# Local attention: mask added in halves of the array, two VectorE pairs merged, one PSUM tensor, steps in another order

**Profiler page.** How to read it: one execution, slowest core, us unless ns; L and a number is a source line. 1 busy time by engine, 2 the same in 40 slices (tenths; PEclk the granted TensorE clock), 3 DMA queues, 4 the chain that set the end, 5 groups by cost and what they waited for, 6 DMA issues and landing times.

```text
span 373.7 us, 9769 instructions; the slowest of 8 cores (369.8 to 373.7 us)
## 1 busy us (share of the span) xinstructions
PE 342.0 (92%) x3198; PEld 265.8 (71%) x3198; DVE 267.6 (72%) x752; ACT 289.8 (78%) x816; POOL 227.7 (61%) x302
## 2 busy tenths in 40 slices
PE   8967999999999999988988989999899999996885
PEld 8635666777777777665756768777777877775785
DVE  4576675666666666676688989898889988885242
ACT  2495888888888878875468879898989989897641
POOL 1459344384564544556988788688676886882301
PEclk9998999999999999999999999999999999999899
DMA  4994400000000060010111020211112111211000
GB/s 79 210 238 105 121 1 3 1 2 2 1 2 3 0 191 15 3 57 10 36 36 38 2 59 0 48 41 31 40 22 44 38 29 37 44 32 44 14 16 14
DMA packets 24476, 15.93 MB, mean 43 GB/s; under 512 B 13087, under 2 KB 21611, under 8 KB 24427
## 3 DMA queue, kind: packets, MB, share of 16 engines
q1 hardware_dynamic: 24251, 15.25, 17.2%
q10 hardware_dynamic: 176, 0.07, 0.1%
HBM read 9.13 MB, written 0.55 MB: 26 GB/s over the span
## 4 chain that ended last, share of the span: by engine, by line
PE 53%; POOL 12%; ACT 10%; issue 9%; DMA 7%; DVE 5%; SPq 3%; ACTq 0%; DVEq 0%; POOLq 0%
PE bank L825 9%; PE bank L803 8%; PE bank L781 7%; POOL f_rn L1219 5%; ACT f_L L1368 4%; DMA f_rows<-bias_rows 4%; POOL f_causal_L L1199 3%; PE bank L849 3%; PE bank L696 2%; PE bank L698 2%; PE bank L697 2%; PE bank L1889 2%; PE bank L1857 2%; DMA f_hs<-xf 2%; PE bank L1807 2%
## 5 line engine op out<-in xcount | busy, mean ns | idle before, releaser
L365 POOL TENSOR_SCALAR f_causal_L<-f_causal_L,rinv 128x128 f32<-128x128 f32 (+3 forms) x128 | 66.2, 539 | 59.4 <-DVE rinv L644 59.4
L461 ACT ACTIVATE f_causal_L<-f_causal_L,nmax 128x256 f32<-128x256 f32 (+3 forms) x128 | 71.5, 562 | 16.2 <-DVE nmax L629 16.2
L629 DVE CUSTOM_DVE_ANT_0 f_causal_L<-bank,f_rows 128x256 f32<-128x256 f32 (+3 forms) x128 | 58.3, 480 | 18.4 <-PE bank L781 16.2
L1368 ACT ACTIVATE f_L<-bank,f_nmax,f_rn 128x128 f32<-128x128 f32 x128 | 57.1, 472 | 0.3
L803 PE MATMUL bank<-ident,f_causal_L 128*128 128x128 f32 x320 | 46.9, 280 | 3.9 <-issue 1.8
L1199 POOL TENSOR_TENSOR f_causal_L<-f_rows 128x256 f32<-128x256 f32 x64 | 48.7, 785 | 1.7 <-DVE f_rows L1484 0.7
L803 PEld LDWEIGHTS bank<-ident,f_causal_L 128*128 128x128 f32 x320 | 37.7, 144 | 15.0 <-issue 7.8
L1219 POOL TENSOR_TENSOR f_rn<-f_ssq,f_mhalf 128x16 f32<-128x16 f32 x16 | 46.6, 2915 | 1.1 <-DVE f_ssq L1537 0.6
L825 PE MATMUL bank<-causal_PT,v 128*64 128x512 f32 (+3 forms) x256 | 38.0, 439 | 0.4 <-DVE f_acc L672 0.4
L1226 POOL TENSOR_TENSOR f_L<-f_L,f_rinv 128x512 f32<-128x512 f32 x16 | 16.6, 1040 | 25.5 <-DVE f_rinv L1569 25.5
L246 ACT ACTIVATE causal_PT<-bank 128x512 f32<-128x512 f32 x48 | 28.4, 591 | 4.1 <-PE bank L803 4.1
(11 more groups left out here) (176 smaller groups left out, 928.6 us busy)
## 6 DMA issues: line engine op xcount, KB each, us to landing
f_causal_L<-f_causal_L SPq DMA_DIRECT2D x28, 128.0 KB, 2.3
f_rows<-bias_rows SPq DMA_DIRECT2D x3, 512.0 KB, 13.5
f_w_raw<-in_L_ffn_wqkv SPq DMA_DIRECT2D x1, 768.0 KB, 5.5
f_rows<-in_L_ffn_wqkv SPq DMA_DIRECT2D x1, 768.0 KB, 7.7
f_w<-in_L_ffn_w SPq DMA_DIRECT2D x2, 341.0 KB
f_acc<-in_L_attn_x SPq DMA_DIRECT2D x2, 256.0 KB, 8.2
f_rows<-bias_rows SPq DMA_DIRECT2D x2, 256.0 KB, 8.0
f_causal_L<-in_L_attn_Wv SPq DMA_DIRECT2D x2, 256.0 KB, 8.3
```

The lines of the kernel that those rows point to most:

```text
L365: nc.gpsimd.tensor_scalar(t, t, rinv[:, h % RING, a, i:i + 1], 1.0, ALU.mult, ALU.mult).then_inc(s_N, 1)
L461: nc.scalar.activation(t, t, ACT.Exp, bias=nmax[:, ep % RING, a, i:i + 1], scale=-1.0, accum_out=rsum[:, ep % RING, a, i:i + 1]).then_inc( ...
L629: nc.vector.tensor_tensor_reduce(out=L[:, p % RING, a, LOFF[i]:LOFF[i] + (i + 1) * P], in0=ps_s[a][i], in1=bias_tab[:, 2 * p + a, T - (i + ...
L1368: nc.scalar.activation(L[:, r, a, k, :], ps_s[a][:, k * P:k * P + P], ACT.Exp, bias=nmax[:, r, a, k:k + 1], scale=rn[:, r, 2 * k + a:2 * k ...
```

**Timings so far.**

- time, median of 3 runs: 375.89 us (375.82 to 377.24)
- profiled execution: its time, span of its slowest core: 375.55 us, 373.7 us
- spans of the 8 cores: 369.8 to 373.7 us
- granted TensorE clock, by core: 0.984 to 0.989
- busy, share of the span: TensorE 342.0 us (92%), ScalarE 289.8 (78%), VectorE 267.6 (72%), GpSimd 227.7 (61%)
- chain that ended last, by engine: TensorE 53%, GpSimd 12%, ScalarE 10%, issue 9%, DMA 7%, VectorE 5%

**Reference program.**

```python
xn = layernorm(x)                        # x: (16, 512, 128)
x + causal_attention(xn) + transformer(xn)

# causal_attention: 16 heads of 64, scores + relative bias, all 512 keys, softmax, @ Wo + bo
# transformer, 2 layers, 8 heads of 64, windows of 64:
h = shift_token(x)                       # second half of the channels comes from the row before
q, k, v = split(h @ wqkv)                # 128 -> 3 * 512
q, k = l2norm(q) * qs, l2norm(k) * ks
q, k = rotary_xpos(q, k)                 # q*cos*scale + rotate_half(q)*sin*scale, k with 1/scale
sim  = 8 * q @ [k of the window before, k of this window].T
sim  = where((i < j) | (i > j + 64) | (j == -1), -max, sim)
x = x + (softmax(sim) @ v) @ wo
h = layernorm(shift_token(x)) * g + b
a, g = split(h @ w1 + b1)                # hidden 341
x = x + (a * gelu(g)) @ w2 + b2
```

**Patch.** The mask of the local attention is put into PSUM by one product per half of the heads. Except for the first tile of a batch, each of the two products now uses 64 of the 128 rows of the array, one the upper and one the lower, with two 64-wide identities side by side as the other operand. The two rotary products of q (and of k) become one VectorE instruction over both tables, and the row maxima of the two score banks become one instruction over both; for that, the 8 PSUM banks are one tensor. The buffer for building the masks now lies in `hs`. The step lists of all five engines are put in another order, and more transformer steps are made in the causal drain.

```diff
+            row = slice(DH * a, DH * a + DH) if t > 0 else slice(0, P)
+            same = w["two_ident_r"][row].rearrange("p r q -> p (r q)") if t > 0 else ident_r[:]
-            nc.tensor.matmul(ps_s[a][:]..., ident_r[:], mask[:, min(t, 1), :].unsqueeze(1).to_broadcast([P, FC, P]),
-                             start=True, stop=False, skip_group_check=True)
+            nc.tensor.matmul(ps_s[a][:]..., same,
+                             mask[row, min(t, 1), :].unsqueeze(1).to_broadcast([row.stop - row.start, FC, P]),
+                             start=True, stop=False, skip_group_check=True)
...
+    nc.gpsimd.tensor_tensor(w["two_ident_r"][:], c["ident"][:, 0:WIN].unsqueeze(1).to_broadcast([P, 2, WIN]),
+                            c["ident"][:, WIN:P].unsqueeze(1).to_broadcast([P, 2, WIN]), ALU.add)
...
-        for n in range(2):
-            last = nc.vector.tensor_tensor(ab[:, r, k, n, :]..., src[:]...,
-                                           w["tab"][l][:, g % TT, 2 * k + n, :].unsqueeze(1)..., ALU.mult)
+        nc.vector.tensor_tensor(ab[:, r, k]..., src[:]....unsqueeze(1).to_broadcast([P, 2, FH, DH]),
+                                w["tab"][l][:, g % TT, 2 * k:2 * k + 2, :].unsqueeze(2)..., ALU.mult)
...
-            nc.vector.tensor_reduce(rmax[:, a, :], ps_s[a][:]..., AX.X, ALU.max)       # for each a
+        nc.vector.tensor_reduce(rmax[:]..., c["both_scores"].rearrange("p (x j) -> p x j", j=P), AX.X, ALU.max)
...
-             "bank": [ctx.enter_context(nc.psum_tensor(f"bank{i}", [P, 512], F32)) for i in range(8)]}
+             "banks": ctx.enter_context(nc.psum_tensor("banks", [P, 8, 512], F32))}
+        c["bank"] = [c["banks"][:, n, :] for n in range(8)]
+        c["both_scores"] = c["banks"][:, 4:6, :].rearrange("p b q -> p (b q)")
```

In the causal drain TensorE now also makes project_k(1), input_T(2), scores(0), project_q(2), project_v(1) and q_T(1). On GpSimd the four steps prepare_attention(1, n), which scale layer 1's tables, and prepare_mlp(l, n), which split the MLP's weights, moved:

```diff
# GpSimd, run(): slots of the steps
-  prepare_attention(1, n): n = 0 at s 0, 1 at 1, 2 at 6, 3 at 7;   prepare_mlp: (0,0) 7, (0,1) 7, (1,0) 13, (1,1) 14
+  prepare_attention(1, n): n = 0 at s 1, 1 at 2, 2 at 9, 3 at 11;  prepare_mlp: (0,0) 9, (0,1) 9, (1,0) 12, (1,1) 13
```

More of the change, by code:

```diff
@@ L341, in local @@
                     rotate_q(0)
+                    norms(0)
                     rotate_k(0)
-                    norms(0)
             scale_of(0)
@@ L415, in value_out @@
                 nc.scalar.activation(v[:, t, half * 512:half * 512 + 512], src[:], ACT.Copy).then_inc(s_Ve, 1)
-            run, (input_high, k_T_out, square_k, square_q) = transformer_scalar(nc, act, c, w)
+            run, (input_high, k_T_out, q_T_out, square_k, square_q) = transformer_scalar(nc, act, c, w)
             def local(b, p, place):
@@ L427, in local @@
                     square_k(0)
+                elif here == (0, 7):
+                    input_high(1)
                 elif here == (1, 3):
-                    input_high(1)
+                    square_q(1)
+                    square_k(1)
+                elif here == (1, 5):
+                    k_T_out(0)
                 elif here == (1, 7):
-                    square_q(1)
+                    q_T_out(0)
                 elif here == (3, 8):
-                    square_k(1)
-                    k_T_out(0)
+                    input_high(2)
+                    square_q(2)
             weight_high(0, 0)
@@ L561, in low @@
                                         ALU.subtract).then_inc(s_low, 1)
-            run, (clip, input_low, normalise_k, rotary_products_k, rotary_products_q, sum_k, sum_q, values_out) = transformer_vector(nc, dve, c, w)
+            run, (clip, input_low, inverse_even, maxima, normalise_k, probs_odd, rotary_products_k, rotary_products_q, sum_k, sum_q, values_out) = transformer_vector(nc, dve, c, w)
             def local(b, p, place):
@@ L573, in local @@
                     sum_q(0)
-                    rotary_products_k(0)
                     sum_k(0)
                     clip(0)
+                    rotary_products_k(0)
+                    input_low(1)
                 elif here == (1, 3):
-                    input_low(1)
+                    values_out(0)
                 elif here == (1, 5):
-                    values_out(0)
+                    normalise_k(0)
+                    rotary_products_q(1)
                 elif here == (2, 5):
-                    rotary_products_q(1)
-                    normalise_k(0)
                     sum_q(1)
+                    sum_k(1)
+                    clip(1)
+                    rotary_products_k(1)
+                    input_low(2)
+                    maxima(0)
+                    rotary_products_q(2)
                 elif here == (3, 5):
-                    sum_k(1)
-                    rotary_products_k(1)
+                    normalise_k(1)
+                    values_out(1)
                 elif here == (3, 7):
-                    clip(1)
+                    probs_odd(0)
+                    inverse_even(0)
             nc.vector.memset(ext[:, P + NREL:EXT], NEG).then_inc(s_ext, 2)
@@ L719, in values_of @@
                         (wv_hi[:, col], wv_lo[:, col])).then_inc(s_V, 1)
-            run, (input_T, k_T, project_k, project_q, project_v, q_T) = transformer_tensor(nc, pe, c, w)
+            run, (input_T, k_T, project_k, project_q, project_v, q_T, scores) = transformer_tensor(nc, pe, c, w)
             pe.wait_ge(s_id, 1)
@@ L726, in local @@
                 here = (p, place) if b == B else None
-                if here == (0, 2):
+                if here == (0, 1):
                     input_T(0)
+                elif here == (0, 2):
                     project_q(0)
@@ L731, in local @@
                     project_k(0)
+                elif here == (1, 0):
+                    input_T(1)
                 elif here == (1, 2):
-                    input_T(1)
                     project_v(0)
+                elif here == (1, 3):
+                    q_T(0)
+                    project_q(1)
                 elif here == (1, 5):
-                    project_q(1)
+                    project_k(1)
+                elif here == (1, 7):
+                    k_T(0)
                 elif here == (2, 4):
-                    project_k(1)
+                    input_T(2)
+                    scores(0)
+                    project_q(2)
                 elif here == (3, 4):
-                    q_T(0)
-                    k_T(0)
+                    project_v(1)
+                elif here == (3, 8):
+                    q_T(1)
             def keep_busy(n):
@@ L1025, in build_masks @@
 def build_masks(nc, pool, c, w):
-    s_prep, bands = w["s_prep"], w["bands"]
+    s_prep, bands = w["s_prep"], c["hs"][:, 0:3, :]
     nc.gpsimd.memset(w["next_row"][:], 0.0).then_inc(w["s_next_row"], 1)
@@ L1032, in build_masks @@
     nc.gpsimd.memset(w["mhalf"][:], -0.5).then_inc(s_prep, 1)
-    nc.gpsimd.memset(c["hs"][:], 0.0).then_inc(w["s_hs_zero"], 1)
     nc.gpsimd.tensor_copy(w["ident_r"][:], c["ident"][:]).then_inc(s_prep, 1)
-    nc.gpsimd.memset(bands[:], 0.0).then_inc(s_prep, 1)
-    pool.wait_ge(s_prep, 3)
+    nc.gpsimd.memset(bands, 0.0).then_inc(s_prep, 1)
+    nc.gpsimd.tensor_tensor(w["two_ident_r"][:], c["ident"][:, 0:WIN].unsqueeze(1).to_broadcast([P, 2, WIN]),
+                            c["ident"][:, WIN:P].unsqueeze(1).to_broadcast([P, 2, WIN]), ALU.add).then_inc(s_prep, 1)
+    pool.wait_ge(s_prep, 4)
     nc.gpsimd.affine_select(out=bands[:, 0:2, :], in_=bands[:, 0:2, :], compare_op=ALU.is_ge, fill=NEG, base=0,
@@ L1046, in build_masks @@
                             pattern=[[-1, P]], channel_multiplier=1).then_inc(s_prep, 1)
-    pool.wait_ge(s_prep, 7)
+    pool.wait_ge(s_prep, 8)
     nc.gpsimd.memset(bands[:, 0, 0:WIN], NEG).then_inc(s_prep, 1)
-    pool.wait_ge(s_prep, 8)
+    pool.wait_ge(s_prep, 9)
     nc.gpsimd.tensor_copy(w["mask"][0:WIN], bands[0:WIN, 0:2, :]).then_inc(s_prep, 1)
     nc.gpsimd.tensor_copy(w["mask"][WIN:P], bands[WIN:P, 2:3, :].to_broadcast([WIN, 2, P])).then_inc(s_prep, 1)
-    pool.wait_ge(s_prep, 10)
+    pool.wait_ge(s_prep, 11)
+    nc.gpsimd.memset(c["hs"][:], 0.0).then_inc(w["s_hs_zero"], 1)
 LAST = DEPTH * 4 - 1
@@ L1170, in transformer_sync @@
     for s in range(SLOTS):
[L1171 to L1175, removed]
+        mlp_row(pair(s - 5))
         mlp_load(pair(s - 4))
+        shifted_0(tile(s + 1, 1))
+        shifted_1(tile(s - 1, 0))
+        shifted_0(tile(s + 2, 0))
+        store(pair(s - 5))
         values_before(tile(s - 3, 1))
-        shifted_0(tile(s, 1))
-        mlp_row(pair(s - 4))
+        values_before(tile(s - 2, 0))
+        shifted_1(tile(s - 1, 1))
     sp.wait_ge(w["s_stored"], 16 * PAIRS)
@@ L1268, in run @@
         for s in range(SLOTS):
-            rotate_q(tile(s - 9, 0))
+            rotate_q(tile(s - 9, 1))
+            if s == 5:
+                fill(2)
+            rotate_k(tile(s - 9, 1))
+            low(pair(s - 11))
+            if s == 1:
+                fill(1)
+            norms(tile(s - 9, 1))
+            if s == 9:
+                prepare_mlp(nc, pool, w, 0, 0)
```

(125 more changed lines are left out.)

2 lines of the change are left out of this document (1 added, 1 removed).

**Forecast.** The prediction took TensorE's own work and a few waits to set the end: 375.9 us less 2.8 (mask), 2 (waits) and 2 (ramp) gave 369.1, stated as 369.0 us, range 362.5 to 376.0.

**Outcome.** The kernel needs nearly the same time, 0.47% less.

The changed kernel took 374.05 us (median of 19 runs) beside 375.89 us of the kernel before (median of 19). The ratio is 0.9953, 95% interval 0.9936 to 0.9971: 1.8 us less, 1.1 to 2.4. Ratios and intervals leave out the executions of a slower state (one of the 19 of each kernel here), so they can differ a little from the quotient of two medians. The profiled execution took 372.91 us, span 371.1 us on its slowest core, core 5; the eight spans are 367.9 to 371.1 us.

The account below looks back on a forecast made before the run.

Parts of the forecast that it names:

- So the end moves with TensorE's own work and these few waits: From 190 to 345 us: TensorE is full, its named waits small (2.7, 2.1 and 2.0 us), so removing its work shortens the time.
- The mask in halves: In 12 of 16 tiles: two half-array mask products overlap, about 0.24 instead of 0.47 us, saving 2.8 us.
- The merged VectorE instructions: On VectorE: 48 fixed starts of some 0.06 us dropped, counted as nothing because VectorE doesn't end last.
- The other lists: Before input_T: second() stands eight steps ahead instead of six, so most of the 2.1 us shifted-row wait goes; 2 us counted.
- 2 us in the ramp: In the ramp: GpSimd's chain loses two table products and later weight parts, and some steps move into the causal tail; 2 us.
- The prediction's rival: In eight slots: instructions wait in turn for ScalarE or VectorE, 0.7 us net each, about 381 us; chance of slower 0.13.

Follow-up runs that it names:

- fillers: Kernel before with products of the identity put into five waits of TensorE from about 336 to 350 us: 375.21 us, ratio 1.0050.

**Why the prediction was wrong about the size.**

The forecast was 369.0 us, 6.9 us less; the change brought 1.8 us. The direction was right, the size was four times too large. The main cause: the time of a slot isn't set by TensorE's own work, although TensorE is busy 96% of it. With the mask products of 12 tiles left out of the kernel before (about 5.6 us of TensorE's work) the ratio was 1.003, and the four steady slots of the transformer, measured between its first and fifth product with w2, fell from 85.00 to 84.68 us only. In these slots the chain of work that ended last lay on TensorE for 36.2 of 84 us; the rest was ScalarE, the stores and the DMA that bring the shifted rows back, VectorE, and the steps between them. With the table loads of gelu left out, 10.3 us of ScalarE's work, the same slots took 83.28 us. So a slot is a ring through several engines, each with a fixed list that waits for its neighbour; which link sets it after TensorE and ScalarE wasn't isolated.

- "So the end moves with TensorE's own work and these few waits" (6.8 us, for copied values, shifted rows and probabilities). This is the step that failed. The busy share of 96% has modelled ends of overlapping instructions in it, and it doesn't tell what ends last: it was 96% before and 96% after the change, and 93.5% with the mask left out, at nearly the same time.
- The mask in halves was to save 2.8 us. The two half products do overlap: both together last 0.50 us in TensorE's timeline, where one lasts 0.49. The Trainium skill ("TensorE: Matmul & The Clock Gate", Part 3, The mechanism) says that products on different row groups of the array run at once; the trace agrees. Even the local saving is near the 0.23 us a tile that were forecast: with the old lists and the new instructions, the first score product came 0.43 instead of 0.64 us after the start of the mask. The step from that saving to the end is what failed: this kernel was no faster (ratio 1.0009), and with full mask products put back in the changed kernel, its ramp (first projection to first product with w2) and four steady slots were 0.17 us longer together. For the first tile of a pair in the new order the second mask product starts only when ScalarE's last exponential of the tile before has freed its bank (in one slot the exponential ends at 286.95 us and the product starts at 287.0), and the scores behind it, at 287.54, come after kT's copy, at 287.44.
- The merged VectorE instructions: "VectorE isn't what ends last, so I count nothing." Wrong in both directions. Two rotary products had taken 1.20 us from start to start of what follows, since they overlap, and the merged one takes 1.14 in the new order and 1.20 in the old; it is little, yet in the ramp VectorE is an engine that the others wait for. With the new order but the old instructions the ramp took 68.3 to 68.6 us even where the clock held, with the merges and still the full mask 67.5 us. In the four steady slots the merged kernels were the slower ones: 84.60 instead of 84.27 us in the new order, and with all new instructions 85.28 instead of 85.00 us in the old. Why isn't shown.
- The other lists were to save 2 us of waits. The 2.1 us wait for shifted rows did go, and the DMA left the chain, but second(), the product with w2, now waits 3.0 us for the gate. The new order alone saved 0.73 us in four slots, the whole change 0.54 us.
- They were to save 2 us in the ramp as well. The first scores did start 2.1 us earlier (15.4 instead of 17.5 us after the first projection), and by the fourth tile the lead was used up, in a chain that runs on GpSimd up to 200.7 us and mostly on VectorE from there to 213.6 us: 0.20 us is left at the first product with w2.
- Not foreseen: TensorE's clock in the drain, behind the four steady slots. In the profiled executions 1.56 of the typical core's 2.34 us lie there. All 8 cores of the kernel before fell to 1.2 GHz between 342 and 356 us, none of the changed kernel did before 364 us, and where a core with the old order did not fall, it took 13.2 us for that piece, as the new order does (13.15). So the drain itself isn't shorter. Without the clock the marks give 0.8 us. The part that is clock was in no term of the forecast; as far as it made the change faster, that was luck. How much of the measured 1.8 us is clock stays open, since it changes from execution to execution. In single traces with gelu and without fillers, 8, 6 and 3 of 8 cores fell there with the old order, and 0, 1 and 2 with the new. The trace of the kernel before had more falls than most: its mean granted clock over the cores was 0.986, that of the executions of this kernel beside the experiments 0.991, that of the changed kernel's 0.993. So 1.56 us is more than the clock gave in the median.
- The prediction's rival, a new order that makes engines wait in turn and costs 0.7 us in each slot, was real in part: the order alone was 0.46% slower than the kernel before. But it came through VectorE in the ramp and the clock behind it; the four steady slots got 0.73 us shorter.

**What to carry to other kernels.**

When three engines are over 85% busy and each walks a fixed list, don't sum one engine's work: ask of each removed piece which wait ends later than it, read how much of the ending chain that engine has in the stretch (here 36 of 84 us, at 96% busy), or remove the whole piece once and look. Here leaving out 5.6 us of TensorE's work gained nothing, which one run shows. A local saving and a new order are judged together: neither alone was faster (ratios 1.0009 and 1.0046), both were 0.5% faster. And compare pieces between marks on all cores, since the spread among cores (3 us at the first projection) and single falls of the clock are as large as such a gain or larger.

**What the runs showed of the hardware.**

- TensorE's clock fell to 1.2 GHz in single cores behind waits: for 3 to 7 us, at a cost of 0.3 to 2.7 us each by the marks. With the new lists alone a wait of 2.2 us had a fall behind it in 4 of 8 cores, in the changed kernel one of 1.6 us at the same place in none; in the drain it was several of 0.7 to 1.1 us. The same waits had falls behind them in some cores and not in others, and in some kernels and not in others. Less work can so mean more time: without the mask the wait before one tile's scores grew from 0.77 to 1.7 us and 5 of 8 cores fell in the ramp, in the trace of the kernel before none.
- In the new order VectorE's scaling of k and GpSimd's rotation meet. From 235 to 324 us on core 2 of the changed kernel, then of the kernel before (busy us, mean ns):

```profile
L1223 POOL TENSOR_TENSOR f_causal_L<-f_rows 128x256 f32<-128x256 f32 x33 | 28.4, 885 | 2.6 <-DVE f_rows L1507 2.3
L1567 DVE TENSOR_TENSOR f_causal_L<-f_causal_L,f_rn 128x512 f32<-128x512 f32 x8 | 7.3, 911 | 0.0
```

```profile
L1199 POOL TENSOR_TENSOR f_causal_L<-f_rows 128x256 f32<-128x256 f32 x32 | 24.6, 796 | 0.5
L1545 DVE TENSOR_TENSOR f_causal_L<-f_causal_L,f_rn 128x512 f32<-128x512 f32 x8 | 5.5, 687 | 0.8 <-POOL f_causal_L L1199 0.8
```

The same instructions last 911 instead of 687 ns and 885 instead of 796 ns; with the new lists and the old instructions it is so too (884 ns for the scaling), so it comes with the order. The Trainium skill ("SBUF — State Buffer", Who interferes with whom) says that VectorE and GpSimd share one pair of ports as an exclusive lock; the rows fit it (a pair of rotations took 2.29 instead of 1.43 us beside a scaling of 1.14 us). What this costs the whole kernel wasn't isolated.
